# Row maxima of a four-layer attention kernel's first layer: kept in the score bank and spread per pair of heads

**Profile.** One profiled execution on the slowest core, in us unless ns is written; L12 is line 12 of the kernel. 1 busy time (PEld: TensorE's weight loads), 2 busy tenths in 40 slices (PEclk: granted clock), 3 DMA queues, 4 the chain that ended last, 5 costly groups with the idle time before them and its releaser, 6 DMA issues. The chain is left out here.

```text
span 328.2 us, 7932 instructions; the slowest of 8 cores (324.4 to 328.2 us)
## 1 busy us (share of the span) xinstructions
PE 284.5 (87%) x2384; PEld 253.0 (77%) x2384; DVE 178.7 (54%) x366; ACT 181.7 (55%) x428; POOL 173.2 (53%) x184
## 2 busy tenths in 40 slices
PE   4789998598999998899899999889997799898791
PEld 4677776476798987878789998779996689786561
DVE  1689767943456623425555555555553531579915
ACT  4555667445554367336377884188867266335430
POOL 3245449634554988610277764387747425048501
PEclk9999999879999999999999999999999999999998
DMA  4574444743352453340690442015331250000000
GB/s 109 144 251 147 105 107 106 170 112 99 99 153 57 98 138 108 127 112 24 172 186 14 129 131 66 1 65 131 66 130 27 103 147 0 2 0 2 1 2 33
DMA packets 14536, 30.13 MB, mean 92 GB/s; under 512 B 2720, under 2 KB 9248, under 8 KB 13984
## 3 DMA queue, kind: packets, MB, share of 16 engines
q1 hardware_dynamic: 14496, 29.63, 33.4%
HBM read 29.36 MB, written 0.26 MB: 90 GB/s over the span
## 5 line engine op out<-in xcount | busy, mean ns | idle before, releaser
L2380 POOL TENSOR_TENSOR l_probs<-l_probs,l_rden 128x256 f32<-128x256 f32 x32 | 19.6, 612 | 23.7 <-DVE l_rden L2474 23.3
L2415 ACT ACTIVATE l_probs<-l_psS,l_peak 128x129 f32<-128x129 f32 x64 | 23.1, 367 | 15.6 <-DVE l_peak L2454 15.4
L562 ACT ACTIVATE l_probs<-l_psT 128x1024 f32<-128x1024 f32 x16 | 16.4, 1024 | 17.1 <-PE l_psT L805 17.1
L2454 DVE TENSOR_REDUCE l_peak<-l_psS 128x2 f32<-128x258 f32 x32 | 13.7, 427 | 18.5 <-PE l_psS L2546 18.3
L2247 POOL TENSOR_TENSOR l_w_odd<-stage,l_w_odd 128x512 fp32r<-128x512 f32 x16 | 20.4, 1278 | 6.1 <-ACT l_w_odd L2243 5.8
L2463 DVE TENSOR_SCALAR l_q_t<-l_psW,l_bq 128x256 f32<-128x256 f32 x32 | 15.5, 484 | 11.7 <-PE l_psW L44 10.6
L2560 PE MATMUL l_psA<-l_probsT,kv_v 128*128 128x128 f32 x128 | 19.9, 278 | 2.1 <-ACT l_probsT L2424 1.9
L220 POOL TENSOR_TENSOR kv_w_odd<-stage,kv_w_odd 128x512 fp32r<-128x512 f32 x11 | 14.1, 1285 | 14.2 <-ACT kv_w_odd L209 14.2
L44 PE MATMUL l_psW<-hT,w_shared 128*128 128x256 f32 x132 | 20.8, 295 | 0.4 <-DVE hT L1633 0.3
L1692 POOL TENSOR_TENSOR l_s_sb<-l_s_sb,l_peak 128x1024 f32<-128x1024 f32 (+1 forms) x8 | 14.3, 1790 | 11.2 <-DVE l_peak L1783 11.2
L658 DVE TENSOR_REDUCE l_peak<-l_psS 128x4 f32<-128x1024 f32 x16 | 19.4, 1215 | 0.8 <-PE l_psS L789 0.8
(11 more groups left out here) (300 smaller groups left out, 814.2 us busy)
## 6 DMA issues: line engine op xcount, KB each, us to landing
stage<-in_l_kv SPq DMA_DIRECT2D x16, 512.0 KB, 4.1
stage<-in_l_qo SPq DMA_DIRECT2D x16, 512.0 KB, 5.8
kv_rows<-in_l_vrows SPq DMA_DIRECT2D x32, 128.0 KB, 4.3
stage<-in_m_w SPq DMA_DIRECT2D x4, 1024.0 KB, 5.9
stage<-in_l_w SPq DMA_DIRECT2D x2, 512.0 KB, 9.5
stage<-in_l_w SPq DMA_DIRECT2D x2, 256.0 KB, 4.7
l_rows<-in_l_rows SPq DMA_DIRECT2D x1, 384.0 KB, 5.4
kv_v<-in_l_w SPq DMA_DIRECT2D x1, 320.0 KB, 4.4
```

The costliest lines, as they stand in the source:

```text
L562: act.activation(probs[:, m:m + 2], psT[:, :, :].rearrange("p h (k q) -> p h k q", k=LB), ACT.Exp, scale=SCALE).then_inc(expd, 1)
L2380: pool.tensor_tensor(p, p, rden[:, h % 2].rearrange("p (b a) -> p b a", a=1) .to_broadcast([P, GROUP, P]), ALU.mult).then_inc(normed, 1)
L2415: ins = act.activation(probs[:, h % 2, b], psS[h % 2][:, b, 0:KEYS], ACT.Exp, bias=peak[:, h % 2, b:b + 1], accum_out=den[:, h % 2, b:b + 1])
```

**Starting point.**

| what | before |
|---|---|
| median of 3 runs | 330.76 us |
| the profiled execution | 329.77 us |
| its span, slowest core (core 1) | 328.2 us |
| spans of cores 0 to 7 | 327.3, 328.2, 326.2, 324.4, 324.4, 327.8, 325.8, 328.1 us |
| PE / DVE / ACT / POOL busy | 87% / 54% / 55% / 53% |
| layer 0's maxima (L658), core 1 | x16, 14.4 to 68.9 us, 1215 ns median |
| L834 waiting for `spread` (L668), 14 to 72 us, core 1 | 5.2 us in 4 waits, longest 3.4 |
| the same wait on core 0, 3, 4, 5 and 7 | 4.5, 3.0, 1.8, 4.2, 4.1 us |
| L666 over the span of core 1 | x8, 173 / 176 / 4104 ns (least, median, most) |
| L668 likewise | x8, 174 / 176 / 1198 ns |

**Computes.**

```python
x = _L0_xattn_ref(x, ctx_2048, Wq, Wk, Wv, Wo, bo, 16)     # changed
x = _L1_xattn_ref(...)   # 16 heads, then an MLP
x = _L2_xattn_ref(...)   # two cross attentions, 16 heads of width 128, then an MLP
x = _L3_xattn_ref(...)   # grouped-query attention, layer norm

# inside _L0_xattn_ref, q, k, v of shape (B, 16, 8, 256)
attn = jnp.einsum('bhdi,bhdj->bhij', q, k) * scale
attn = jax.nn.softmax(attn, axis=-1)
out = jnp.einsum('bhij,bhdj->bhdi', attn, v).reshape(B_, Cq, Lq)
return _conv1x1(Wo, out) + bo[None, :, None] + query
```

**Patch.** The maxima go into the first four columns of the score bank that they were taken from. They are spread for each pair of heads, so at each of the 16 steps, and not for four heads at every second one; the high part is made by a tensor_scalar that reads the score bank (PSUM), and the low part's first operand is the same place. The next scores (and later users of the bank) wait for the low part, as the maxima lie in the bank till then. The tile `peak` goes.

```diff
-        peak = t.sb("peak", [P, 2, 4, LB])
...
                     dve.wait_ge(scored, s + 1)
-                    dve.tensor_reduce(peak[:, n % 2, 2 * half:2 * half + 2].rearrange("p h q -> p (h q)"),
-                                      psS[:, :, :].rearrange("p h (q k) -> p (h q) k", q=LB), AX.X, ALU.max,
-                                      negate=True).then_inc(peaked, 1)
-                    if half:
-                        hi = spread[:, n % 2].rearrange("p q (h c) -> p h q c", h=4)
-                        dve.wait_ge(peaked, s + 1)
-                        if n >= 2:
-                            dve.wait_ge(q_built, n - 1)
-                        dve.tensor_tensor(hi[:, :, :, TOP], peak[:, n % 2], peak[:, n % 2], ALU.max).then_inc(p_hi, 1)
-                        dve.wait_ge(p_hi, n + 1)
-                        dve.tensor_tensor(hi[:, :, :, TOP + 1], peak[:, n % 2], hi[:, :, :, TOP].bitcast(F32),
-                                          ALU.subtract).then_inc(p_lo, 1)
+                    dve.tensor_reduce(psS[:, 0, 0:2 * LB], psS[:, :, :].rearrange("p h (q k) -> p (h q) k", q=LB), AX.X,
+                                      ALU.max, negate=True).then_inc(peaked, 1)
+                    peak = psS[:, 0, 0:2 * LB].rearrange("p (h q) -> p h q", h=2)
+                    hi = spread[:, n % 2].rearrange("p q (h c) -> p h q c", h=4)[:, 2 * half:2 * half + 2]
+                    dve.wait_ge(peaked, s + 1)
+                    if n >= 2:
+                        dve.wait_ge(q_built, n - 1)
+                    dve.tensor_scalar(hi[:, :, :, TOP], peak, 1.0, 0.0, ALU.mult, ALU.add).then_inc(p_hi, 1)
+                    dve.wait_ge(p_hi, s + 1)
+                    dve.tensor_tensor(hi[:, :, :, TOP + 1], peak, hi[:, :, :, TOP].bitcast(F32),
+                                      ALU.subtract).then_inc(p_lo, 1)
...
                     if s >= 1:
-                        pe.wait_ge(peaked, s)
+                        pe.wait_ge(p_lo, s)
...
-                    pe.wait_ge(p_lo, n + 1)
+                    pe.wait_ge(p_lo, 2 * n + 2)
...
-                        pe.wait_ge(peaked, LAST)
+                        pe.wait_ge(p_lo, LAST)
```

**Effect.** Change in run time: -0.48%.

The changed kernel takes 328.29 us (median of 20 runs), the kernel before 329.77 us over its own 20 runs (330.76 in the first three). The ratio of the two is 0.9952, 95% interval 0.9933 to 0.9970: 0.48% faster, or 1.6 us of 329.8. The forecast was 4.5 us.

A forecast was written before the change was run, and what follows sets the result against it. TensorE's fixed order, stopped by spread maxima, was taken as the bound. Core 1 would gain 5.8 us (7.9 removed, less 0.6 and 1.5), but cores 3 and 4 limit the gain to 4.5: 326.2 us, range 323.3 to 329.6.

The forecast's parts named there:

- The main cause: Spreading the maxima: GpSimd keeps VectorE out of SBUF for 4.10 us; expected to go once both small operations read the score bank.
- 5.2 us of waits for the spread: TensorE's waits on core 1 for the spread maxima, claimed to be removed: 5.2 of 7.9 us in all.
- a gain of 5.8 us: Core 1's predicted net gain: 7.9 us removed, less 0.6 us for the first step and 1.5 us for dense steps.
- its 4.5 us: Whole-kernel gain: cores 3 and 4, ending near 323.5 us, limit it to 328.2 - 323.5 = 4.7 us, rounded down.
- the clock term of 2.7 us: Core 1 after TensorE's stall: 6 us at a granted clock of 0.55, about 2.7 us lost, claimed to come back.
- the cost of the later release: Score bank released 0.63 us later: charged 0.6 us for the first step, 1.5 us for dense steps before 35 us.
- The fear that 0.63 us would bind at all 16 steps: Strongest way to a slower end: the score bank's release costs 10.1 us, less 7.9 us removed, giving 333 us.

**Why the prediction was right about the cause and wrong about the size.**

**The main cause.** The kernel became 0.48% faster (0.9952, interval 0.9933 to 0.9970) because the two small operations that spread the maxima now read PSUM, so that GpSimd no longer holds them up. Before, four of eight cores had one of over 3 us, 4.10 us at most, and these were the four slowest cores; after, all take 0.17 us on every core. With the new schedule but the maxima in SBUF the kernel stood at 1.0019 of the time before: the gain is not the schedule. This is what the prediction said, and it held. What was not separated is the form of the high part, which also went from reading the maxima twice to reading them once.

**Where the holds come from.** On core 1 the 4.10 us ended 0.03 us after the last of GpSimd's back-to-back operations. With four of GpSimd's operations (and the four of ScalarE that feed them) moved to earlier steps, and nothing else changed in the kernel before, no spread took over 1.33 us and the time fell to 0.9905.

**What failed: the size of the gain, taken from single cores.** The prediction summed core 1, with 5.2 us of waits for the spread, to a gain of 5.8 us, and core 1 gained 3.4 us (328.2 to 324.8). The mean of the 8 cores had 3.5 us of such waits (1.8 to 5.2). The prediction did see that cores 3 and 4, both at 324.4 us, had less to gain, and its 4.5 us comes from putting them near 323.5 us as the new slowest. They came out at 324.3 and 326.7 us. On core 4 the removed 1.8 us came back in full as 1.8 us of waiting for the score bank, and its wait for the rounded queries rose from 1.1 to 2.3 us. Part of it was chance: core 4 reached its first maxima 1.3 us later than before (15.35 against 14.05 us). And some core is always late: in the median run of the changed kernel the slowest core spans 326.7 us, 2.1 us more than the mean of its eight, and a slowest core at 323.5 us leaves no room for that.

**What failed: the clock term of 2.7 us.** On core 1 the stretch at about 1.2 GHz that followed the 3.4 us stall did go, as predicted. But only three of eight cores (0, 1 and 5) had such a stretch after 60 us, and core 5 still has one after the change, at 56 to 64 us. Core 1 got another one near 20 us (0.57 over 4 us, or 1.7 us lost) that it had been spared before, as six of the eight cores have after the change and seven had before. So about 1 us of clock came back on the mean core (2.6 us lost before, 1.5 after), and not 2.7. Of this, 0.6 us is the later stretches that follow stalls; the rest is the stretch near 20 us, for which no cause is shown.

**What was missing: part of the removed wait is taken back at ScalarE.** TensorE now arrives earlier at the queries that ScalarE rounds, and ScalarE, in its fixed order, stands about 2 us at a load of later weights ahead of them (on core 4, 2.2 us; on core 5 the profile puts the 3.0 us at the same place down to a matmul of TensorE's). TensorE's wait for the rounded queries rose from 1.0 to 1.7 us on the mean core. The prediction has no term for it. With five of those loads cut to a quarter it fell to 0.1 us and the changed kernel came to 0.9888 of before; this is the one faster kernel whose interval lies clear of the changed kernel's. The kernel before gained 0.4% from the same cut, so the loads hold up both kernels. That they hold up the changed one more is shown by the waits and not by the times: 2.3 us between the two kernels with short loads against 1.6 with full ones lies within the intervals.

**What was about right: the cost of the later release.** The prediction charged 2.1 us for the score bank's later release and held the rest to be hidden. The wait grew by 1.3 us on the mean core, in steps 0 and 1 alone; at the other steps nothing waits. And giving the first four heads the old release gained nothing that can be measured (0.9945 against 0.9952), as 0.7 us of it turned into a wait for the spread itself. The fear that 0.63 us would bind at all 16 steps was unfounded.

**The sum by the mean core.** Of TensorE's waits 3.5 us were removed; added were 1.3 us at the score bank, 0.8 at the rounded queries and 0.3 at the bank of the key and value sums (0.2 to 0.6): about 1.1 us net. With about 1 us of clock that makes 2.1 us, and from the one profiled execution to the other the mean core's span fell by 2.2 us (326.5 to 324.3). The slowest core's time fell by 1.5 us there and by 1.6 us over all runs, as the core that is now slowest was not one of those held for long. What stays open is how much of the clock part is chance, as one execution of each kernel was traced.

**What to carry to other kernels.**

When VectorE's smallest operations take microseconds, look at what GpSimd runs beside them: keep one of the operands in PSUM, or break up GpSimd's run. The first left no operation held; the second left none held over 1.33 us, and here it was no worse (0.9905 against 0.9952, with overlapping intervals). Doing both added nothing on top that can be measured (0.9917).

Size such a gain from all cores and not from the slowest one: its longest waits and its slow clock stretches are partly luck, and another core sets the time afterwards. Sum the mean core, then add how far the slowest stands above the mean, here 2.1 us.

In a kernel of fixed orders, ask what the freed engine meets next. Here it was a rounding step behind a load, which showed as a 1 us wait in the trace of before already.

**What the runs showed of the hardware.**

- A VectorE operation on 8 numbers per partition, with both inputs in SBUF, was held through four GpSimd operations in a row (4.10 us), and one on 4 numbers, in the kernel with the new schedule and the maxima in SBUF, for 3.76 us, each time until 0.03 to 0.04 us after GpSimd's run ended. It was not let in between them; other spreads of the same kernels were let in after one, with 0.3 to 1.3 us. What decides between the two, these runs do not show.
- In the same busy stretch, VectorE operations with one operand in PSUM kept their time: 0.17 us for the small ones, although the low part's other input and both outputs lie in SBUF.
- A reduction that writes its result into the bank it reads took 1225 ns against 1215 ns with the result in SBUF (means of 16 on core 1).
- Before the change, TensorE's stalls of 2.7, 3.4 and 3.0 us on cores 0, 1 and 5 were each followed by a stretch at about 1.2 GHz; core 7's of 2.4 us was not. After it, core 5's stall of 2.5 us was.
- A slow clock near 20 us comes and goes from core to core of one execution: seven of eight cores before, six of eight after.
